# A two-layer graph kernel on one core: part of the search moves into phase one, four dense slices move out of it, and VectorE halves the last four tiles of each group

## The chip, the cores and the metric

The kernel runs on one core of one Trainium2 chip, in one launch. The metric is the device time in microseconds (us), the median of three runs. The profile and the trace come from one profiled execution; its own time stands beside its span in the table below.

## What is computed

There are 25,000 edges from `src` to `dst`, sorted by `dst`, over 100,000 nodes with 32 features. Cut to what matters:

```
h = relu(layernorm(x))
# layer 0, one message for each edge
xs, xv = parts of h[src], h[dst]                # 16 scalars, 16 vectors of 3
hid = sqrt(2) * relu(edge_attr_10 @ W1 / sqrt(10))   # 16 hidden units
w   = (hid @ W2 / 4).reshape(E, 7, 16, 8)       # 7 weight blocks for each edge
s_out, g_out, v_out = tensor product of xs, xv, directions and w
msg = [1.593*tanh(s_out), 1.593*tanh(g_out) * v_out] * edge_weight
x = x + segment_sum(msg, dst)
h = relu(layernorm(x))
# layer 1, attention over the edges, 4 heads
score = (Q[dst] . K[src]) / sqrt(32), softmax over the edges of one receiver
x = x + mean over heads(sum(softmax * V[src])) @ Wout
```

The directions come from `edge_attr_3`.

## The kernel before

**Layout.** The edges lie on 128 partitions with T = 196 columns (tiles) each. Seven tiles are a group (GA = 7), so there are 28 groups (NG). GpSimd gathers the rows of `src` and `dst` (L688), two indirect DMAs a tile.

**Phase one** runs over the 28 groups. For each tile TensorE forms the tensor product of the turned feature stacks with W2 (`product`, L1087 to L1091), and the result is multiplied with the hidden units: by VectorE for tiles 0, 1, 3, 4 and 6 (L1446), by ScalarE for tiles 2 and 5 (L822, 16 instructions a tile). The sum over the 16 hidden units is then done on TensorE, by matmuls with the identity that add up in PSUM (`sum_tiles`, L1096). For the first three tiles VectorE has added one half of the hidden units to the other before (L1439, into `first_half`), so that `sum_first` has 16 matmuls; `sum_rest`, for the last four, has 32. TensorE's order is written out by hand: in group g it forms products 0 and 1, turns the embeddings of group g+1 (`turn_emb`, L1057), forms product 2, sums the last four tiles of group g-1 (`sum_rest`), forms product 3, sums the first three of group g-1, and so on. The outputs go through Tanh on ScalarE (`gates`), become messages, and running sums over the sorted edges are kept in `run`, which is stored to DRAM in four parts. ScalarE copies the turned feature stacks (L810) at the end of a group; the normalization there takes a square root.

**Dense slices.** Beside the edges, each node's row must be normalized and added to the output. This is done in 28 slices of 124 x 29 rows. A slice is loaded into one of two `xin` buffers (L573), goes through sums (L1456), centring, a square with its sum on ScalarE (L782), variance, scaling and addition (L1476), and is stored (L581). Loads and stores are issued by SP in a fixed order: store slice d, then load slice d+2 into the same buffer. 17 slices run in phase one (`SLICE1` gives the groups), two around the crossing (`GAP`), nine in the steps of the search.

**The search.** For each edge the kernel needs the row of the running sums that belongs to its `src`. 14 chunks of 14 tiles are searched: SP spreads the chunk's `src` over all partitions (`spread_src`, L605), VectorE compares it with the first `dst` of each partition (`search_steps`, L1601), TensorE multiplies the result with the `dst` values (L1160 to L1162, three small matmuls a tile, in pairs of tiles over two banks), ScalarE counts with a Sigmoid and an accumulator (`compare`, L912), VectorE decodes the counts into row numbers (`decode`, L1608 to L1623), and GpSimd gathers the 14 rows (L708). Each chunk needs the one before it on all of these. All 14 chunks come behind phase one. The first five surround the crossing, in which the running sums are joined across partitions and `run` is reloaded; the other nine make up a loop (`for j in range(STEPS)`), each step with one dense slice. The first seven steps of the loop also hold one block each of four groups of the normalization of the `dst` rows (`dst_centre`, `dst_variance`, `dst_scale`).

**Phase two** is the attention, again over 28 groups, and ends with the scatters of GpSimd (L715).

Of the kernel before, what the change touches and what calls it, by code (L numbers as in the profile page):

```python
# [13 lines left out]
P = 128  # L14
# [16 lines left out]
def build_gnn(nc, x, src, dst, attr10, attr3, weight, W1, W2, Wq, Wk, Wv, Wout, out):  # L31
# [49 lines left out]
    SLICE1 = {g: d for d, g in enumerate(g for g in range(-1, NG) if g not in (2, 5, 8, 11, 14, 16, 17, 20, 22, 24, 25, 27))}  # L81
# [6 lines left out]
    C1 = 5  # L88
    STEPS = NCHUNK - C1
    D2 = len(SLICE1) + 2  # L90
    PER = -(-(ND - D2) // STEPS)
    assert NBLK * NB == NG and NBLK < STEPS
# [6 lines left out]
    assert all(m in SLICE1 for m in MARKS[1:-1])  # L99
# [7 lines left out]
    with ctx:  # L107
# [67 lines left out]
        at += NR * MOUT * 3  # L175
        assert at <= T * FEAT
# [73 lines left out]
        late = sb("halves_or_steps", [P, CT * P // 2 + 4 * T])  # L250
        first_half = part(late, 0, 2 * FIRST, HID // 2, OG)
# [8 lines left out]
        found_i = sb("found_i", [P, CT], I32)  # L260
        found_pad = sb("found_f", [P, 2, 16])
# [100 lines left out]

        is_last_p = part(small, 0, T)
# [10 lines left out]
        assert at <= 512 and CT <= 16  # L374
# [59 lines left out]
        s_half = sem("first_tiles_halved")  # L434
        s_sumA = sem("first_tiles_summed")
# [32 lines left out]
        s_S = sem("steps_ready")  # L468
        s_diff = sem("differences_ready")
# [71 lines left out]
        def _(sp):  # L541
# [83 lines left out]
            for c in range(1, C1 + 1):  # L625
                sp.wait_ge(s_S, c)
                spread_src(c)
                if c == 1:
                    sp.wait_ge(s_fixd, 16)
                    sp.dma_start(run[:, :, :], rs_rows).then_inc(s_back, 16)  # L630
                if c == 2:
                    store(GAP[0])
                if c == 3:
# [98 lines left out]
        def _(act):  # L732
# [102 lines left out]

            def keep_run(g, b):
# [19 lines left out]
            def group(k, b):  # L856
# [29 lines left out]
                if next1:  # L886
                    turned(g + 1, 1 - b, range(2, NCH))

# [14 lines left out]
            def compare(c, pairs):  # L903
# [3 lines left out]
                for i in pairs:  # L907
                    act.wait_ge(s_diff, c * PAIRS + (i + 1))
# [7 lines left out]
            for c in range(C1):  # L916
                compare(c, range(PAIRS))
                if c < len(GAP):
                    dense_square(GAP[c])
                    dense_deviation(GAP[c])  # L920
# [989 lines left out]
```

## Time and profile before

| | |
|---|---|
| median of three runs | 1339.73 us (1338.28 to 1341.5) |
| profiled execution, its own time | 1338.6 us |
| its span | 1336.8 us |
| TensorE busy | 811.6 us (61%) |
| VectorE busy | 937.5 us (70%) |
| ScalarE busy | 832.8 us (62%) |
| GpSimd busy | 802.2 us (60%) |
| mean granted clock of TensorE | 0.755 of full speed |

Busy times are sums over the whole span, so they say nothing of a single stage; the stages have different limits. "PEld" is the loading of TensorE's weights, which overlaps its matmuls. A number in brackets behind an instruction is the idle time ahead of it with what ended it.

### The profile page before, as it was taken

How to read it: one execution, taken by the hardware profiler on the slowest of the kernel's cores; microseconds unless marked ns; L12 is line 12 of the kernel's file. 1: busy time of each engine (PE TensorE's matmuls, PEld its weight loads, DVE VectorE, ACT ScalarE, POOL GpSimd, SP SyncE). 2: the span in 40 equal slices, each digit the busy share in tenths (PEclk: the TensorE clock that was granted, in tenths of full speed). 3: DMA queues.
4: the chain of work that ended last, by engine and by line, in shares of the span. 5: the costliest groups of instructions: out<-in, count | busy, mean ns of one | idle time of the engine just before them, and what ended most of it. 6: DMA issues, size and time to landing. Idle time of an engine off the chain costs nothing.

```text
span 1336.8 us, 15707 instructions
## 1 busy us (share of the span) xinstructions
PE 811.6 (61%) x4467; PEld 617.6 (46%) x4467; DVE 937.5 (70%) x1754; ACT 832.8 (62%) x2399; POOL 802.2 (60%) x796
## 2 busy tenths in 40 slices
PE   0247878778787877877732213131337877886872
PEld 0135656556575656756611112121226665665652
DVE  5567787776868686686436357483658999998983
ACT  0346786867768686787452337372548777777761
POOL 6676676766666676650045557675755666655664
PEclk9997777777777878778855555555569898999896
DMA  5112121212111021110142133333200000000000
GB/s 123 18 44 51 27 63 24 56 28 86 34 44 40 12 67 39 39 38 1 63 173 77 39 91 107 80 107 77 64 10 7 9 9 9 9 9 9 9 9 7
DMA packets 41914, 60.37 MB, mean 45 GB/s; under 512 B 18705, under 2 KB 32325, under 8 KB 41572
## 3 DMA queue, kind: packets, MB, share of 16 engines
q1 hardware_dynamic: 13464, 46.79, 11.2%
q0 software_dynamic: 25184, 12.32, 6.2%
q8 instruction: 37, 0.61, 0.2%
q10 hardware_dynamic: 3180, 0.26, 0.2%
q14 instruction: 49, 0.40, 0.1%
HBM read 40.33 MB, written 19.37 MB: 45 GB/s over the span
## 4 chain that ended last, share of the span: by engine, by line
PE 30%; ACT 25%; issue 16%; DVE 12%; another core or an unknown queue 9%; DVEq 5%; DMA 2%; SPq 1%; POOL 0%; ACTq 0%; POOLq 0%
PE sums L1096 13%; ACT h1d_or_products L822 5%; ACT below L912 3%; ACT features_or_rows L979 3%; PE tens L1087 2%; PE tens L1091 2%; DVE h1d_or_products L1446 2%; DMA xin<-in_x 1%; ACT L968 1%; PE tens L1200 1%; PE turnB L1229 1%; ACT L951 1%; PE tens L1090 1%; PE turnB L1232 1%
## 5 line engine op out<-in xcount | busy, mean ns | idle before, releaser
L688 POOL DMA_INDIRECT x_rows<-in_x,src_index x196 | 204.7, 1044 | 127.7 <-PE tens L1091 59.1
L715 POOL DMA_INDIRECT out_dram<-agg_or_stacks,scatter_index x196 | 193.6, 988 | 134.1 <-ACT agg_or_stacks L986 79.9
L708 POOL DMA_INDIRECT agg_or_stacks<-run_sums,sum_row_index x196 | 200.7, 1024 | 118.9 <-DVE sum_row_index L1623 59.9
L688 POOL DMA_INDIRECT x_rows<-in_x,dst_index x196 | 198.4, 1012 | 61.8 <-issue 59.3
L1446 DVE TENSOR_TENSOR h1d_or_products<-tens,hid 128x768 f32<-128x768 f32 x140 | 131.4, 953 | 125.5 <-PE tens L1091 98.6
L1096 PE MATMUL sums<-h1d_or_products,ident 128*128 128x192 f32 x896 | 212.8, 413 | 3.3 <-DVE h1d_or_products L1446 3.3
L1096 PEld LDWEIGHTS sums<-h1d_or_products,ident 128*128 128x128 f32 x896 | 204.5, 254 | 6.6 <-DVE h1d_or_products L1446 3.5
L822 ACT ACTIVATE h1d_or_products<-tens,hid 128x48 f32<-128x48 f32 x896 | 175.9, 335 | 11.7 <-remote 9.0
L1160 PE MATMUL sums<-one_column,halves_or_steps 128*128 128x1 f16 x112 | 22.1, 197 | 173.9 <-DVE halves_or_steps L1601 75.4
L1160 PEld LDWEIGHTS sums<-one_column,halves_or_steps 128*128 128x128 f16 x112 | 14.1, 126 | 195.0 <-DVE halves_or_steps L1601 75.1
L912 ACT ACTIVATE below<-sums,bias_of_src 128x196 bf16<-128x196 f32 x112 | 46.5, 420 | 82.6 <-remote 41.9
L979 ACT ACTIVATE features_or_rows<-stack_turned,is_last 128x132 f32<-128x132 f32 x196 | 86.1, 523 | 4.8 <-DVE stack_turned L1772 2.8
L782 ACT ACTIVATE dsqr<-dcen 124x928 f32<-124x928 f32 x28 | 27.3, 975 | 91.7 <-issue 70.7
L1200 PE MATMUL tens<-gbd,features_or_rows 128*128 128x512 f32 x56 | 39.8, 799 | 61.0 <-ACT features_or_rows L959 60.2
L1608 DVE CAST found_i<-counts_greater 128x14 int32<-128x14 f32 x14 | 2.4, 171 | 95.4 <-ACT below L912 88.5
L1096 PE MATMUL sums<-halves_or_steps,ident 128*128 128x144 f32 x448 | 65.6, 297 | 5.0 <-issue 4.9
L1087 PE MATMUL tens<-w_of_scalars,stack_turned 96*128 96x384 f16 x98 | 38.5, 392 | 48.5 <-ACT h1d_or_products L822 18.4
L912 ACT ACTIVATE below<-turnB,bias_of_src 128x196 bf16<-128x196 f32 x84 | 34.8, 421 | 52.9 <-remote 39.9
L1087 PE MATMUL tens<-w_of_scalars,agg_or_stacks 96*128 96x384 f16 x98 | 39.0, 398 | 46.4 <-ACT h1d_or_products L822 23.4
L1229 PE MATMUL turnB<-features_or_rows,ident 128*128 128x132 f32 x448 | 58.2, 284 | 10.4 <-ACT features_or_rows L979 10.4
L1772 DVE TENSOR_TENSOR_SCAN stack_turned<-run,tens 128x1024 f32<-128x1024 f32 x28 | 63.3, 2261 | 0.0
L1096 PEld LDWEIGHTS sums<-halves_or_steps,ident 128*128 128x128 f32 x448 | 58.2, 193 | 8.4 <-issue 6.5
(331 smaller groups left out, 2340.4 us busy)
## 6 DMA issues: line engine op xcount, KB each, us to landing
src_everywhere<-src_by_columns SPq DMA_DIRECT2D x14, 896.0 KB
xin<-in_x SPq DMA_DIRECT2D x27, 449.5 KB
out_dram<-xin SPq DMA_DIRECT2D x27, 449.5 KB
x_rows<-in_x,src_index POOLq DMA_INDIRECT x196
x_rows<-in_x,dst_index POOLq DMA_INDIRECT x196
run<-run_sums SPq DMA_DIRECT2D x1, 3136.0 KB
agg_or_stacks<-run_sums,sum_row_index POOLq DMA_INDIRECT x196
out_dram<-agg_or_stacks,scatter_index POOLq DMA_INDIRECT x196
```

The costliest lines, as they stand in the source:

```text
L688: nc.gpsimd.indirect_dma_start(xs[:, t, side, :], None, x, bass.IndirectOffsetOnAxis(ap=idx[:, t:t + 1], axis=0)).then_inc(s_gath[g % LEAD ...
L708: nc.gpsimd.indirect_dma_start(aggr[:, t, :], None, rs, bass.IndirectOffsetOnAxis(ap=ridx[:, t:t + 1], axis=0)).then_inc(s_rsg[t // GA], 16)
L715: nc.gpsimd.indirect_dma_start(out, bass.IndirectOffsetOnAxis(ap=sidx[:, t:t + 1], axis=0), aggr[:, t, :], None, bounds_check=N - 1, oob_i ...
L822: last = nc.scalar.activation(prod[:, 2 * t:2 * t + 2, j, :], bank[:, :, j * OG:(j + 1) * OG], ACT.Copy, scale=hid[:, b, t, j:j + 1])
L912: last = nc.scalar.activation(below[:, t % 4], bank[:, j * T:(j + 1) * T], ACT.Sigmoid, bias=of[:, t:t + 1], scale=256.0, accum_out=to[:, ...
L979: last = nc.scalar.activation(head_rows[:, t, :], numer[:, b, :, 1 + t], ACT.Copy, scale=last_of_first[:, g * GA + t:g * GA + t + 1])
L1087: nc.tensor.matmul(bank[:, 0:HID * OG], stackT[b][:, TURNS * t, :], w_s[:].rearrange("c j o -> c (j o)"), start=True, stop=True)
L1096: mm = nc.tensor.matmul(sums[:, a * OUTS:b * OUTS].rearrange("p (c o) -> p c o", o=OG), ident[:], terms[:, :, j, :], start=(j == 0), stop= ...
L1200: nc.tensor.matmul(bank[:, 0:4 * P], rowsT[:, b, 0, at], w[:, :, :].rearrange("p t e -> p (t e)"), start=True, stop=True)
L1229: nc.tensor.matmul(head_sum, ident[:], head_rows[:, t, :], start=(t == 0), stop=(t == GA))
L1446: v.tensor_tensor(prod[:, 2 * t:2 * t + 2], tens[(b + t) % 2][:, :].rearrange("p (a c) -> p a c", a=2)[:, :, 0:HID * OG].rearrange("p a (j ...
L1772: v.tensor_tensor_scan(numer[:, b, 0:HF].rearrange("p n t -> p (n t)"), decay[:, b, 0:HF].rearrange("p n t -> p (n t)"), terms.rearrange(" ...
```

## The change

**Search.** The first two chunks (28 tiles, `S1 = 2`) are searched in phase one, one tile a group: `search_early(g)` at the end of group g on TensorE and `count_early(g)` at the end of it on ScalarE. They use a free part of the bank `small`, in which `turn_emb` and `hidden_product` write too; so `turn_emb(n)` now waits for the count of group n-2. VectorE makes the steps of the two chunks in groups 0 and 14, and decodes all 28 rows at once (`decode_early`) at the crossing. SP spreads the next chunks in groups 1 and 15. The crossing comes ahead of the search of chunk 2 on TensorE.

**Dense slices.** 13 slices in phase one, in every second group; two around the crossing; 13 in the loop. The loop now has seven steps of one chunk each; the first six hold two slices, the last one. ScalarE does the square of the second slice behind eight of a chunk's 14 compares. The last decoding comes inside the loop's end instead of behind the first source rows.

**Sums.** `halve_rest(g-1)` on VectorE, behind its second multiplication of group g, adds one half of the hidden units of the last four tiles to the other, in place; `sum_rest` has 16 matmuls instead of 32, in every group (`DRAIN = NG`). `first_half` moves into another buffer, since `late` now holds the steps of the search.

The diff, cut to its core:

```diff
-    SLICE1 = {g: d for d, g in enumerate(g for g in range(-1, NG) if g not in (2, 5, 8, 11, 14, 16, 17, 20, 22, 24, 25, 27))}
+    SLICE1 = {g: d for d, g in enumerate(range(-1, NG - 4, 2))}
-    C1 = 5
+    S1 = NG // CT
+    C1 = S1 + 5
-    PER = -(-(ND - D2) // STEPS)
+    PER = -(-(ND - D2) // NBLK)
+    DRAIN = NG
+    SPREADS = (1, CT + 1)
+        early_in = small[:, P + GA * HID:P + GA * HID + T]
+        early_parts = small[:, P + GA * HID + T:P + GA * HID + T + S1 * CT]
...
# SP
-            for g, d in SLICE1.items():
-                store(d)
-                load(d + 2)
+            for g in range(-1, NG):
+                if g in SLICE1:
+                    store(SLICE1[g])
+                    load(SLICE1[g] + 2)
+                if g in SPREADS:
+                    c = SPREADS.index(g) + 1
+                    sp.wait_ge(s_S, c)
+                    spread_src(c)
-            for j in range(STEPS):
+            for j in range(NBLK):
...
# ScalarE
+            def count_early(t):
+                act.wait_ge(s_diff1, t + 1)
+                nc.scalar.activation(below[:, t % 4], early_in, ACT.Sigmoid, bias=bias_q[:, t:t + 1], scale=256.0,
+                                     accum_out=greater[:, t:t + 1]).then_inc(s_cnt1, 1)
                 if next1:
                     turned(g + 1, 1 - b, range(2, NCH))
+                count_early(g)
-            for j in range(STEPS):
-                for i, d in enumerate(slices_of(j)):
+            for j in range(NBLK):
+                first, *more = slices_of(j)
+                dense_square(first)
+                dst_square(j)
+                dense_deviation(first)
+                dst_deviation(j)
+                compare(C1 + j, range(4))
+                for d in more:
                     dense_square(d)
-                    if i == 0 and j < NBLK:
-                        dst_square(j)
                     dense_deviation(d)
-                if j < NBLK:
-                    dst_deviation(j)
-                compare(C1 + j, range(PAIRS))
+                compare(C1 + j, range(4, PAIRS))
...
# TensorE
             def turn_emb(n):
                 pe.wait_ge(s_embB, n + 1)
                 if past(n, 0):
                     pe.wait_ge(s_embS, n)
+                if past(n, 1):
+                    pe.wait_ge(s_cnt1, n - 1)
-                sum_tiles(prod[:, 2 * FIRST:], HID, FIRST, GA).then_inc(s_sumB, 1)
+                n = HID
+                if g >= NG - DRAIN:
+                    pe.wait_ge(s_rest, g - (NG - DRAIN) + 1)
+                    n = HID // 2
+                sum_tiles(prod[:, 2 * FIRST:], n, FIRST, GA).then_inc(s_sumB, 1)
+            def search_early(t):
+                pe.wait_ge(s_S, t // CT + 1)
+                pe.wait_ge(s_hid, min(t + 2, NG))
+                of = steps[:, t % CT * P:(t % CT + 1) * P]
+                nc.tensor.matmul(early_parts[:, t:t + 1], of, one_col[:], start=True, stop=True)
+                nc.tensor.matmul(early_in, of, dhi[:], start=True, stop=False)
+                nc.tensor.matmul(early_in, of, dlo[:], start=False, stop=True).then_inc(s_diff1, 1)
                 product(g, b, 6)
                 if more:
                     turn_units(g + 1, 1 - b, range(2, NCH))
+                search_early(g)
-            search(0, range(PAIRS))
             cross(FEAT, 0)
-            for c in range(1, C1):
-                search(c, range(PAIRS))
-
-            for c in range(C1, NCHUNK):
+            search(S1, range(PAIRS))
+            for c in range(S1 + 1, NCHUNK):
                 search(c, range(PAIRS))
...
# VectorE
+            def halve_rest(g):
+                v.drain()
+                dve.wait_ge(s_tact, (g + 1) * NACT)
+                rest = prod[:, 2 * FIRST:]
+                v.tensor_tensor(rest[:, :, 0:HID // 2, :], rest[:, :, 0:HID // 2, :], rest[:, :, HID // 2:, :], ALU.add
+                                ).then_inc(s_rest, 1)
                 multiply(g, b, 0)
                 multiply(g, b, 1)
+                if g % CT == 0:
+                    search_steps(g // CT)
+                if past(g, max(NG - DRAIN, 0)):
+                    halve_rest(g - 1)
+            halve_rest(NG - 1)
+            search_steps(S1)
-            search_steps(0)
+            take_early()
-            decode(0)
-            search_steps(1)
+            decode(S1)
+            search_steps(S1 + 1)
-            for j in range(STEPS):
-                for i, d in enumerate(slices_of(j)):
+            for j in range(NBLK):
+                first, *more = slices_of(j)
+                dense_sums(first, dsum_p)
+                v.drain()
+                dense_centre(first, dsum_p)
+                dst_centre(j)
+                if past(j, 0):
+                    dst_scale(j - 1)
+                    decode(C1 + j - 1)
+                search_steps(C1 + j)
+                dense_variance(first)
+                dst_variance(j)
+                dense_scale(first, drec_p)
+                dense_add(first)
+                for d in more:
                     dense_sums(d, dsum_p)
                     v.drain()
                     dense_centre(d, dsum_p)
...
                     dense_variance(d)
...
                     dense_scale(d, drec_p)
                     dense_add(d)
+            decode(NCHUNK - 1)
+            dst_scale(NBLK - 1)
...
-            decode(NCHUNK - 1)
```

## Rows read from the trace of the kernel before

**Rows 1.** Busy time by stretch (us busy, instructions; clock, DMA share, GB/s).

```profile
135.00:616.00 481.00, 380.63 (x2141) 295.14 (x2141) 361.00 (x609) 360.57 (x1109) 316.32 (x306) 0.77 0.18 41
...
663.00:771.40 108.40, 29.37 (x214) 17.91 (x214) 52.59 (x110) 40.73 (x151) 54.39 (x55) 0.54 0.28 93
771.40:979.80 208.40, 54.44 (x382) 32.87 (x382) 119.03 (x190) 106.08 (x314) 135.79 (x130) 0.50 0.32 84
979.80:1336.80 357.00, 254.99 (x1240) 201.94 (x1240) 299.04 (x622) 247.64 (x584) 207.77 (x211) 0.87 0.04 9
```

**Rows 2.** Timeline of ScalarE, 574 to 593 us (start, us, operation, idle before).

```profile
574.12 3.14 ACT L822 ACTIVATE h1d_or_products<-tens,hid 128x48 f32<-128x48 f32 x16
...
580.55 0.90 ACT L810 COPY agg_or_stacks<-turnA 96x896 f16<-96x896 f16 x1
...
592.44 0.68 ACT L822 ACTIVATE h1d_or_products<-tens,hid 128x48 f32<-128x48 f32 x3
```

**Rows 3.** Timeline of TensorE, 574 to 593 us.

```profile
577.40 0.48 PE L1087 MATMUL tens<-w_of_scalars,agg_or_stacks 96*128 96x384 f16 x1 [2.07 <-ACT h1d_or_products L822]
...
579.11 0.43 PE L1057 MATMUL small<-ident,emb_of_group 128*70 128x128 f32 x1
...
580.29 6.73 PE L1096 MATMUL sums<-h1d_or_products,ident 128*128 128x192 f32 x32
```

**Rows 4.** Timeline of all engines, 508 to 525 us.

```profile
508.94 3.18 ACT L822 ACTIVATE h1d_or_products<-tens,hid 128x48 f32<-128x48 f32 x16 [0.19 <-PE tens L1091]
...
516.43 7.92 PE L1096 MATMUL sums<-h1d_or_products,ident 128*128 128x192 f32 x32
```

**Rows 5.** Timeline of ScalarE, 522 to 532 us.

```profile
528.11 0.98 ACT L782 ACTIVATE dsqr<-dcen 124x928 f32<-124x928 f32 x1 [5.41 <-issue]
529.11 1.28 ACT L834 ACT_TABLE_LOAD   x1
...
531.59 0.69 ACT L822 ACTIVATE h1d_or_products<-tens,hid 128x48 f32<-128x48 f32 x3
```

**Rows 6.** Stretches with granted clock, matmuls of line 1096 alone.

```profile
580.20:582.90 2.70, 2.60 (x8) 2.61 (x9) 0.50 0.09 12
582.90:587.10 4.20, 4.12 (x26) 3.83 (x24) 1.00 0.13 23
```

**Rows 7.** Groups of instructions by line (count, busy us, mean ns).

```profile
L1439 DVE TENSOR_TENSOR halves_or_steps<-h1d_or_products 128x1152 f32<-128x1152 f32 x28 | 38.1, 1360 | 4.4 <-issue 4.3
...
L912 ACT ACTIVATE below<-sums,bias_of_src 128x196 bf16<-128x196 f32 x112 | 46.5, 420 | 82.6 <-remote 41.9 <-PE sums L1162 17.6 <-issue 12.7
...
L912 ACT ACTIVATION_READ_ACCUMULATOR below<-sums,bias_of_src 128x1 f32 x112 | 22.0, 196 | 0.0
```

**Rows 8.** Timeline of ScalarE, 666 to 669 us.

```profile
666.64 1.28 ACT L912 ACT_TABLE_LOAD   x1
```

**Rows 9.** Timeline of the SP queue, 755 to 960 us.

```profile
810.13 0.26 SPq L581 DMA_DIRECT2D out_dram<-xin  x1
819.23 0.26 SPq L573 DMA_DIRECT2D xin<-in_x  x1
```

**Rows 10.** Timeline of VectorE, 800 to 850 us.

```profile
804.29 1.15 DVE L1601 TENSOR_SCALAR halves_or_steps<-src_everywhere,first_dst 128x1792 f16<-128x1792 f32 x1
...
810.02 1.12 DVE L1456 TENSOR_REDUCE small<-xin 124x29 f32<-124x928 f32 x1
...
823.60 1.12 DVE L1476 TENSOR_TENSOR xin<-xin,dcen 124x928 f32<-124x928 f32 x1
829.28 1.13 DVE L1456 TENSOR_REDUCE small<-xin 124x29 f32<-124x928 f32 x1 [4.55 <-DMA xin<-in_x]
...
838.03 1.29 DVE L1601 TENSOR_SCALAR halves_or_steps<-src_everywhere,first_dst 128x1792 f16<-128x1792 f32 x1
```

**Rows 11.** Waits: who for whom (total us, times, longest us).

```profile
DVE found_i L1608 <- ACT below L912: 88.5, 6, 25.3
ACT below L912 <- remote: 81.8, 15, 12.0
```

More of the change, by code:

```diff
@@ L98, in build_gnn @@
     MARKS = (0, 10, 18, NG - 2, NG)
-    assert all(m in SLICE1 for m in MARKS[1:-1])
+    SPREADS = (1, CT + 1)
+    assert len(SPREADS) == S1
     LEAD1 = 4
@@ L175, in build_gnn @@
         at += NR * MOUT * 3
+        first_half = part(agg, at, 2 * FIRST, HID // 2, OG)
+        at += 2 * FIRST * (HID // 2) * OG
         assert at <= T * FEAT
@@ L246, in build_gnn @@
         numer = part(turned_area, 0, 2, HEADS * F1, GA + 1)
-        late = sb("halves_or_steps", [P, CT * P // 2 + 4 * T])
-        first_half = part(late, 0, 2 * FIRST, HID // 2, OG)
+        late = sb("steps_and_stats", [P, CT * P // 2 + 4 * T])
         vb = sb("src_everywhere", [P, CT * P])
@@ L373, in build_gnn @@
         at += BW
-        assert at <= 512 and CT <= 16
+        assert at <= 512
         terms = tens[1][:, :].rearrange("p (n t) -> p n t", t=GA + 1)
@@ L622, in _ @@
             store_runs(len(MARKS) - 2)
-            for c in range(1, C1 + 1):
+            for c in range(S1 + 1, C1 + 1):
                 sp.wait_ge(s_S, c)
                 spread_src(c)
-                if c == 1:
+                if c == S1 + 1:
                     sp.wait_ge(s_fixd, 16)
                     sp.dma_start(run[:, :, :], rs_rows).then_inc(s_back, 16)
-                if c == 2:
+                if c == S1 + 2:
                     store(GAP[0])
-                if c == 3:
+                if c == S1 + 3:
                     load(GAP[0] + 2)
@@ L914, in compare @@
                     last.then_inc(s_cnt, 1)
-            for c in range(C1):
+            for c in range(S1, C1):
                 compare(c, range(PAIRS))
-                if c < len(GAP):
-                    dense_square(GAP[c])
-                    dense_deviation(GAP[c])
+                if c - S1 < len(GAP):
+                    dense_square(GAP[c - S1])
+                    dense_deviation(GAP[c - S1])
             def dst_square(j):
@@ L1151, in search @@
                 for i in pairs:
-                    if i == 0 and past(c, 0):
-                        pe.wait_ge(s_cnt, c * PAIRS)
-                    elif i > 1 or past(c, 0):
-                        pe.wait_ge(s_cnt, c * PAIRS + (i - 1))
+                    if i == 0 and past(c, S1):
+                        pe.wait_ge(s_cnt, (c - S1) * PAIRS)
+                    elif i > 1 or past(c, S1):
+                        pe.wait_ge(s_cnt, (c - S1) * PAIRS + (i - 1))
                     bank = found_in[i % 2]
@@ L1539, in messages, with search_steps @@
                                      msgT.rearrange("p f t -> p (f t)"), 0.0, ALU.mult, ALU.add).then_inc(s_run, 1)
+            def search_steps(c):
+                dve.wait_ge(s_vb, (c + 1) * 16)
+                if past(c, S1):
+                    dve.wait_ge(s_diff, (c - S1) * PAIRS)
+                elif past(c, 0):
+                    dve.wait_ge(s_diff1, c * CT)
+                v.tensor_scalar(steps[:], vb[:], first_dst[:, 0:1], None, ALU.is_ge).then_inc(s_S, 1)
             dve.wait_ge(s_w2, 16 * N_STACKS)
```

69 lines of the change are left out of this document (35 added, 34 removed).

## The prediction

> **What bounds the kernel now.** I read the stretches first [rows 1]. Phase one takes about 600 of 1336.8 us, the search stretch (663 to 979.8 us) 317 and phase two 357. In steady phase one VectorE is busy for 361 of 481 us, ScalarE for 361, TensorE for 381 and GpSimd for 316: nothing is full, so a chain through several engines sets the pace. The 481 us hold 23 groups, 20.9 us each. In the search stretch VectorE is busy for little more than half of the time and TensorE for a quarter; there waits rule. Phase two is nearly full on VectorE (299 of 357 us), and the diff leaves its body alone.
>
> The second view is the timeline of one group change, 23 to 24 [rows 2, 3]. I count from the end of ScalarE's last multiplication of a group, 574.12 + 3.14 = 577.26. ScalarE ends its last copy of turned units at 580.55 + 0.90 = 581.45 (+4.2). TensorE doesn't wait for that: it turns the next embeddings at 579.11 (+1.85), forms product 2 and starts the 32 sums of the last four tiles at 580.29 (+3.0), which end at 587.02 (+9.8). The next last multiplication starts at 592.44, 5.4 us behind the sums. In group 20 they end at 516.43 + 7.92 = 524.35 [rows 4], 12.2 us behind a last multiplication that ended at 508.94 + 3.18 = 512.12. I take the middle of the two groups, +11.0. In a group with a dense slice the square of the slice and the table load for Tanh stand ahead of the gates, and the next last multiplication starts at 531.59, 7.2 us behind the sums [rows 5].
>
> The third view is VectorE beside the transfer queue in the search stretch [rows 9, 10]. The fourth is the sum of waits [rows 11].
>
> **The sum of the last four tiles.** It goes from 32 matmuls to 16, in all 28 groups. The eight of them before 582.9 took 2.6 us at granted clock 0.50 (1.2 GHz), the others 4.1 us, 0.17 each, at 1.00 (2.4 GHz) [rows 6]. So 16 cost 5.5 us at the low clock with the slower first one, 2.9 us at the high one. TensorE had been busy since 577.40 when the clock rose at 582.9, that is 5.5 us [rows 3, 6]. Now the busy stretch begins later (next part), some 1.2 us ahead of the sums, and they last 5.5 us: nearly all of them come ahead of the rise. I take 5.0, bounds 2.9 and 5.5. The Trainium skill (TensorE: Matmul & The Clock Gate, HAM oscillation) speaks against this edit too: bursts parted by waits pay the throttled clock again each time. By its rule all 16 run throttled, 5.5 us; by half of the row at hand it would be 3.4. The trace agrees with the rule, by the clocks above.
>
> VectorE's new addition is 1536 elements wide. The addition of 1152 takes 1.36 us [rows 7]; by width 1.8. It stands behind VectorE's second multiplication, so it ends near +4.8, and the sums could start there.
>
> **The wait that the search brings.** Each group now searches one tile. On TensorE these are three small matmuls behind the last turned units, in a pause: nothing. On ScalarE it is one Sigmoid of 196 columns, 0.42 and 0.20 us [rows 7], and Sigmoid needs its own table, 1.28 us [rows 8], since a square root came before. ScalarE does this behind its last copy, so it ends near 4.2 + 1.9 = +6.1. turn_emb of the next group waits for the count of the group before, because both use the same PSUM bank. Queued behind it on TensorE are product 2 and the sums. So the turning moves from +1.85 to +6.2, and the sums, 1.2 us behind it, from +3.0 to +7.4. They end at 7.4 + 5.0 = +12.4, against +11.0: 1.4 us later, for 26 groups 36. Late next is the multiplication of tile 2 on ScalarE, from about +4.4 to +7.6, but it then ends near +10.7, ahead of +12.4. VectorE has 1.8 us more, which the pause ahead of its tile 3 takes up.
>
> **The table of Tanh.** Its load stands in the chain of dense groups [rows 5]. With Sigmoid's table in place it may fall away: 12 groups by 1.28 are 15 us. Bounds: 0 and -15. The row of before shows a load from Tanh to Sigmoid [rows 8], not the way back; Relu and Square run behind either table without a load, so that one table serves several functions, and I take -15. The Trainium skill (ScalarE: Activation LUTs, Table sets) lists tanh with sigmoid as well as with exp, which would make it -15; the trace of before shows neither.
>
> **Four dense slices fewer in phase one.** 17 become 13. A group with a slice was 2.2 us longer than one without (7.2 against 5.4 here, more in others): -9.
>
> Phase one: +36 - 15 - 9 = +12, bounds -30 and +30. The last sum has no group behind it and costs nothing.
>
> **The opening of the search stretch.** Two chunks of 14 are gone ahead of it, so chunk 2 does what chunk 0 did. The chain through the crossing runs no longer behind a search: -1. Its search now follows the crossing and ends some 6 us later, beside the reload of the running sums: nothing. But 28 gathers are ready at once and GpSimd issues without a break for longer. ScalarE's waits for TensorE in L912 that the view puts down to an unknown queue sum to 82 us, and VectorE waits 88.5 us for counts [rows 11]. In the timeline the long ones lie late in unbroken runs of gathers. The longest single wait of VectorE for counts is 25.3 us [rows 11], and it stands in this stretch; it may go or come twice. I take +3, bounds -25 and +25.
>
> **The steps with dense slices.** Before, nine steps of one chunk and one slice; now seven steps, six with two slices and the last with one. A slice's buffer must be stored and loaded again: store at 810.13, load at 819.23, data used at 829.28 [rows 9, 10], 19.1 us. The work from the sums of a slice to its end, with the dst block, the last chunk's decoding and the next steps between, took 823.60 + 1.12 - 810.02 = 14.7 us. With one slice a step, two steps share that circle: 804.29 to 838.03, two chunks in 33.7 us. Now the first slice of each step always uses the same buffer, so a step can't be shorter than about 19.1 + 14.7 = 33.8 us, for one chunk. The second slice (sums, centring, variance, scaling and addition at 1.1 us each, and their waits: some 8 us) fits inside. The first step is 31 (it decodes and scales nothing, 2.8 us), then five of 33.7 are 168, and the last step about 32 (9.3 to its steps, 1.2 for them, 4.8 until ScalarE may compare, 14 compares of 0.42 or 6.3, decoding and scaling 3.5, the clearing of buffers and the first source rows 6.8): 231 us, against 208.4 [rows 1]. That is +23. A load that nothing disturbs would save up to 3 us a step (-18); waits of L912 longer than the 11 us of slack add up to 10. Of the two more table loads a step (2.6 us) nothing is seen for the same slack.
>
> Gathers end earlier relative to the last decoding, but phase two begins behind the search on TensorE and behind the last scaling of dst rows; so attention doesn't start earlier. It is unchanged: 0.
>
> **The sum.** +12 - 1 + 3 + 23 = +37. The profiled execution took 1338.6 us, 1.1 below the median of 1339.7; 1338.6 + 37 = 1375.6, and I say 1375. Less than 0.2% (2.7 us) can't be told from no change here.
>
> **The rivals.**
> The forecast, 1361 to 1387: 0.50.
> The clock stays high. If TensorE's smaller pauses kept it at 2.4 GHz, the sums would take 2.9 us and end at +10.3, 0.7 ahead of before: 26 groups give -18 instead of +36, and the sum is -17, 1321 us, faster. It decides from an end at +11.0: there the 36 us are gone, the sum is +1, and what is left is no change; that takes 12 of 16 matmuls at the high clock. For it: search matmuls fill a pause. Against: the clock was 0.50 in the stretch before 582.9, although TensorE's last pause before it was only 2.07 us [rows 3, 6], and the new pause is nearer 4. 0.08.
> The waits of the opening vanish: -25 instead of +3, 1347 us. For it: two chunks fewer have to be compared here. Against: the gathers run on. 0.10, of which a fifth ends below 1342.
> The transfers go faster than I take them (load beside nothing: -18): 1357. 0.14.
> Tanh's load stays, by a compiler that loads it all the same: +15, 1390. 0.10.
> Stalls grow in phase one or in the steps, since ScalarE and TensorE now wait for each other in every group: 1 us a group more, 1401. 0.08.
>
> Range 1343 to 1405: it leaves out the clock case and the ends. Chances from the same cases: faster 0.10, within 0.2% 0.05, slower 0.85.
>
> **What would show it.** Right: turn_emb near 6 us behind ScalarE's last multiplication and waiting for L912's counterpart; the 16 sums near 5 us, mostly at granted clock 0.50; a table load for Sigmoid in each group and none for Tanh; steps of the search 33 to 34 us apart with VectorE waiting for xin; phase two still 357 us. Wrong: if the sums start at +5, if phase one is over 30 us shorter, or if the steps come in under 28 us.

## The result and the profile after

The changed kernel took 1403.31 us (median of 10 runs, 1398.16 to 1405.87), the kernel before beside it 1339.42. The ratio is 1.0473, with a 95% interval of 1.0448 to 1.0499: 64 us slower. The prediction said 1375 and 1343 to 1405. The sign is right and the time lies just inside the range, but the loss is 1.8 times the one that was forecast. The profiled execution has a span of 1404.5 us, 67.7 more than before.

The stretches of the changed kernel, cut at ScalarE's last multiplication of phase one (666.6), the first step with two slices (823.4) and the last decoding (1032.0):

```profile
135.00:630.00 495.00, 314.20 (x1839) 232.60 (x1838) 388.61 (x619) 373.09 (x1149) 338.52 (x306) 0.73 0.18 40
666.60:823.40 156.80, 38.29 (x246) 25.84 (x246) 57.93 (x120) 40.64 (x155) 84.79 (x87) 0.52 0.23 72
823.40:1032.00 208.60, 41.20 (x294) 25.06 (x294) 129.64 (x181) 106.94 (x269) 101.38 (x94) 0.50 0.28 86
1032.00:1404.50 372.50, 258.50 (x1244) 204.40 (x1244) 305.64 (x635) 250.46 (x588) 212.38 (x216) 0.87 0.04 9
```

In the kernel before the last multiplication ended at 651.7, the opening from there to the steps took 771.4 - 651.7 = 119.7 us, and the steps and phase two are in [rows 1]. The opening of the kernel before:

```profile
651.70:771.40 119.70, 39.11 (x262) 27.44 (x262) 54.07 (x112) 41.60 (x153) 54.39 (x55) 0.56 0.27 91
```

So phase one ends 14.9 us later, the opening is 37.1 us longer, the steps are as long as before (208.6 against 208.4), and what follows is 15.5 us longer: 67.7 in sum. Phase one came out as forecast. The opening is the surprise. TensorE, VectorE and ScalarE have at most 4 us more to do there than before (VectorE 57.9 us against 54.1). Only GpSimd has clearly more (84.8 us against 54.4, as more gathers fall into the stretch), and it is the only one that is more than half busy.

A group change of phase one, ScalarE and then TensorE. The last multiplication ends at 587.97:

```profile
584.85 3.12 ACT L838 ACTIVATE h1d_or_products<-tens,hid 128x48 f32<-128x48 f32 x16
...
592.18 1.28 ACT L855 ACT_TABLE_LOAD   x1
593.47 0.42 ACT L855 ACTIVATE below<-small,bias_of_src 128x196 bf16<-128x196 f32 x1
```

```profile
594.13 0.40 PE L1084 MATMUL small<-ident,emb_of_group 128*70 128x128 f32 x1 [3.01 <-ACT below L855]
...
595.21 3.99 PE L1123 MATMUL sums<-h1d_or_products,ident 128*128 128x192 f32 x16
```

The embeddings are turned at +6.16 where they were turned at +1.85 [rows 3], and they wait for the count (L855). The sums start at +7.24. This is the wait that the prediction described.

The opening of the search stretch. First ScalarE, then TensorE, then GpSimd, then two rows of the sums of waits:

```profile
738.64 0.42 ACT L935 ACTIVATE below<-sums,bias_of_src 128x196 bf16<-128x196 f32 x1 [11.47 <-PE turnB L1202]
...
754.75 0.42 ACT L935 ACTIVATE below<-turnB,bias_of_src 128x196 bf16<-128x196 f32 x1 [15.19 <-remote]
...
768.74 0.42 ACT L935 ACTIVATE below<-sums,bias_of_src 128x196 bf16<-128x196 f32 x1 [13.07 <-remote]
```

```profile
736.90 0.37 PE L1202 MATMUL turnB<-dst_steps_low,steps_and_stats 128*128 128x196 f16 x1
739.62 0.19 PE L1200 MATMUL sums<-one_column,steps_and_stats 128*128 128x1 f16 x1 [2.34 <-issue]
```

```profile
692.45 0.97 POOL L724 DMA_INDIRECT agg_or_stacks<-run_sums,sum_row_index  x1 [1.41 <-DMA run_sums<-fixrow,first_row_index]
...
762.94 0.94 POOL L724 DMA_INDIRECT agg_or_stacks<-run_sums,sum_row_index  x1 [0.30 <-issue]
777.39 1.60 POOL L724 DMA_INDIRECT agg_or_stacks<-run_sums,sum_row_index  x1 [13.50 <-DVE sum_row_index L1695]
```

```profile
DVE found_i L1679 <- ACT below L935: 67.4, 4, 34.4
...
ACT below L935 <- remote: 37.3, 5, 15.2
```

The count at 754.75 reads the bank `turnB`, whose last matmul began at 736.90 and took 0.37 us. ScalarE had nothing else to do from 739.56 on. It starts 15.2 us after that, and the profile puts the wait down to an unknown queue ("remote"). The same happens again until 768.74. Meanwhile GpSimd issues 56 gathers without a pause, from 692.45 to 763.9. VectorE, which must decode what ScalarE counts, waits 34.4 us in one piece. A count is called late here when it starts more than 1.5 us after its matmuls and after ScalarE was free. Over the five chunks of the opening the late counts add up to about 70 us (the expectations below say 72), in the five chunks of the opening before to about 38 us.

### The profile page after: what moved, and what is told of

Its sections match the earlier page's. It is cut to its first block, busy times and chain, and to the rows that moved or that the text cites. A ratio compares the mean times of both kernels' runs of the same rounds, so it can differ in the third digit from the quotient of the medians.

```text
span 1404.5 us, 14886 instructions
## 1 busy us (share of the span) xinstructions
PE 726.0 (52%) x4019; PEld 539.2 (38%) x4019; DVE 983.9 (70%) x1774; ACT 846.6 (60%) x2404; POOL 825.2 (59%) x796
## 4 chain that ended last, share of the span: by engine, by line
ACT 25%; DVE 22%; issue 16%; PE 15%; DVEq 7%; another core or an unknown queue 7%; DMA 5%; POOL 1%; SPq 0%; ACTq 0%; POOLq 0%
ACT h1d_or_products L838 6%; PE sums L1123 5%; ACT features_or_rows L1004 4%; DMA xin<-in_x 3%; DVE h1d_or_products L1490 2%; DVE h1d_or_products L1483 2%; ACT below L935 2%; DVEq L1874 2%; ACT L993 2%; DMA out_dram<-xin 1%; ACT agg_or_stacks L826 1%; ACT stack_turned L826 1%; ACT L855 1%; ACT L793 1%
## 5 line engine op out<-in xcount | busy, mean ns | idle before, releaser
L704 POOL DMA_INDIRECT x_rows<-in_x,src_index x196 | 208.3, 1063 | 115.3 <-issue 47.2
L704 POOL DMA_INDIRECT x_rows<-in_x,dst_index x196 | 217.2, 1108 | 63.3 <-issue 61.5
L1123 PE MATMUL sums<-h1d_or_products,ident 128*128 128x192 f32 x448 | 136.8, 491 | 10.9 <-DVE h1d_or_products L1483 10.2
L1200 PE MATMUL sums<-one_column,steps_and_stats 128*128 128x1 f16 x96 | 19.1, 199 | 237.9 <-DVE steps_and_stats L1592 136.4
L1123 PEld LDWEIGHTS sums<-h1d_or_products,ident 128*128 128x128 f32 x448 | 127.9, 309 | 14.7 <-issue 12.6
L1200 PEld LDWEIGHTS sums<-one_column,steps_and_stats 128*128 128x128 f16 x96 | 12.3, 128 | 256.2 <-DVE steps_and_stats L1592 140.1
L935 ACT ACTIVATE below<-sums,bias_of_src 128x196 bf16<-128x196 f32 x96 | 39.8, 419 | 65.8 <-PE sums L1202 19.6
L1237 PE MATMUL tens<-gbd,features_or_rows 128*128 128x512 f32 x56 | 38.4, 773 | 61.6 <-ACT features_or_rows L984 56.1
L1084 PE MATMUL small<-ident,emb_of_group 128*70 128x128 f32 x28 | 11.2, 400 | 103.6 <-ACT below L855 86.2
L1114 PE MATMUL tens<-w_of_scalars,stack_turned 96*128 96x384 f16 x98 | 38.3, 391 | 48.4 <-ACT h1d_or_products L838 25.6
L1266 PEld LDWEIGHTS turnB<-features_or_rows,ident 128*128 128x128 f32 x448 | 58.0, 205 | 13.1 <-ACT features_or_rows L1004 12.3
L1123 PE MATMUL sums<-agg_or_stacks,ident 128*128 128x144 f32 x448 | 62.6, 294 | 0.0
L1123 PEld LDWEIGHTS sums<-agg_or_stacks,ident 128*128 128x128 f32 x448 | 56.9, 191 | 1.8
```

The lines of the kernel that those rows point to most:

```text
L704: nc.gpsimd.indirect_dma_start(xs[:, t, side, :], None, x, bass.IndirectOffsetOnAxis(ap=idx[:, t:t + 1], axis=0)).then_inc(s_gath[g % LEAD ...
L935: last = nc.scalar.activation(below[:, t % 4], bank[:, j * T:(j + 1) * T], ACT.Sigmoid, bias=of[:, t:t + 1], scale=256.0, accum_out=to[:, ...
L1114: nc.tensor.matmul(bank[:, 0:HID * OG], stackT[b][:, TURNS * t, :], w_s[:].rearrange("c j o -> c (j o)"), start=True, stop=True)
L1123: mm = nc.tensor.matmul(sums[:, a * OUTS:b * OUTS].rearrange("p (c o) -> p c o", o=OG), ident[:], terms[:, :, j, :], start=(j == 0), stop= ...
L1237: nc.tensor.matmul(bank[:, 0:4 * P], rowsT[:, b, 0, at], w[:, :, :].rearrange("p t e -> p (t e)"), start=True, stop=True)
L1266: nc.tensor.matmul(head_sum, ident[:], head_rows[:, t, :], start=(t == 0), stop=(t == GA))
```

## The experiments

The experiments were run in three batches, and beside them the kernel before took 1323.74, 1342.85 and 1325.34 us. Kernels are therefore compared by their ratio to the kernel before in the same batch, and stretches by the traces. The traces differ from batch to batch as well: the end of phase one, in kernels whose phase one is the same, was 651.7, 652.0 and 642.4 us with the code of the kernel before and 666.6, 657.8, 663.1 and 660.1 with that of the changed kernel. The mean period of a group differs by up to 0.4 us in such kernels. A difference of that size between two traces of different batches says nothing.

### Gathers held back by four chunks

```diff
                 if i == 0:
                     pool.wait_ge(s_ridx, c + 1)
+                    if c + 4 < NCHUNK:
+                        pool.wait_ge(s_cnt, (c + 4 - S1 + 1) * PAIRS)
```

> Only GpSimd's order of waits changes: before it gathers the rows of chunk c it also waits until chunk c+4 is counted, so the opening of the search stretch holds no long unbroken run of gathers. First theory (ScalarE's waits for finished matmuls come from long unbroken runs of gathers): the 72 us by which the counts of the opening start late shrink to under 25, the opening (from ScalarE's last multiplication to the first step with two slices, 157 us) falls to about 115, and the time to about 1360. Rival (the waits come from SP's transfers or from the crossing's own chain): the opening stays within 5 us of 157, and the time is 1400 or more, since the last gathers come later.

Ratio 1.0566 (1.053 to 1.0602), slower than the changed kernel. Yet the stretches say more than the sum:

```profile
657.80:766.20 108.40, 37.89 (x246) 25.70 (x246) 56.90 (x120) 40.39 (x154) 31.20 (x32) 0.55 0.28 96
...
974.20:1400.60 426.40, 267.51 (x1244) 206.72 (x1244) 304.20 (x634) 252.07 (x588) 260.02 (x266) 0.81 0.05 10
```

The opening fell from 156.8 to 108.4 us, as the first theory had it. The late counts fell to about 23 us, and 21 of them lie in or just behind the one run of 28 gathers (721 to 757 us). But what follows the last decoding grew from 372.5 to 426.4 us. There, 70 gathers were left over and ran in one piece beside the first groups of attention, from 973.0 to 1060.6. ScalarE in that stretch:

```profile
1022.04 0.37 ACT L985 COPY features_or_rows<-turnA 128x256 f32<-128x256 f32 x1 [25.64 <-remote]
...
1071.21 0.35 ACT L1013 COPY agg_or_stacks<-turnB 128x224 f32<-128x224 f32 x1 [40.63 <-remote]
```

Other lines, another phase, the same kind of wait, and longer. Not all of this idle time is lateness of a signal. The matmul that the first one waits for ended at 997.1, so it came 24.9 us late. For the second the matmul itself ended only at 1045.66, and 25.6 us are left. TensorE, too, was slowed there: from 1034.6 on its matmuls stood 2 to 3 us apart. So the first theory is not one of the search: waits for TensorE in another phase are held up too while GpSimd issues indirect DMAs in one long run.

### Sums in 32 matmuls again

```diff
-    DRAIN = NG
+    DRAIN = 0
...
-            halve_rest(NG - 1)
             search_steps(S1)
```

> The changed kernel with DRAIN = 0: VectorE adds no halves of the last four tiles and TensorE sums them in 32 matmuls again. First theory (the halving shortens the chain, the turning of embeddings is what delays it): the sums start where they do now, near +7.2 us behind ScalarE's last multiplication, last 7.6 us instead of 4.8 and end near +14.8; 2.6 us a group more, some 65 in all, 1468. Rival (VectorE is the bound of phase one now, so its 1.76 us a group are what the edit costs): no more than 1403, down to 1355.

Ratio 1.0968 (1.0931 to 1.1005), 0.0495 above the changed kernel: 66 us, where 65 were expected. One group's sums, and the turning ahead of the next ones:

```profile
594.60 7.88 PE L1123 MATMUL sums<-h1d_or_products,ident 128*128 128x192 f32 x32
...
617.12 0.40 PE L1084 MATMUL small<-ident,emb_of_group 128*70 128x128 f32 x1 [3.31 <-ACT below L855]
```

The sums start at +7.25 as before the edit and end at +15.3 instead of +12.2 (medians of 22 groups). Once the turning is late, the halving shortens the chain one for one. The rival (VectorE bounds phase one) is out. Within the batch the traces say the same: phase one ends at 719.5 here and at 657.8 in the kernel with gathers held back, whose phase one is that of the changed kernel.

### The early count ahead of the square root

```diff
# ScalarE
                 multiply(g, b, BY_ACT[1])
+                count_early(g)
...
                     turned(g + 1, 1 - b, range(2, NCH))
-                count_early(g)
# TensorE
                 product(g, b, 5)
+                search_early(g)
...
-                search_early(g)
```

> The changed kernel with the early search one place earlier on both engines: TensorE searches the tile behind product 5 and ScalarE counts it right behind its last multiplication, ahead of the square root and of the last turned units. First theory (turn_emb's wait for the count is what makes the sums start late): the turning of embeddings goes back from +6.1 to about +1.9 us, the sums start near +4.8, held by the halving, and the period falls by 2.4 us, 63 in all; Tanh's table load comes back in the 12 groups with a slice, 15 us: 1355. Rival (something else in the chain of ScalarE holds the group): the turning comes back to +1.9, but phase one gains less than 15 us: 1390 to 1405.

Ratio 1.0446 (1.0408 to 1.0484): 0.003 better, near the rival. TensorE:

```profile
599.58 0.40 PE L1084 MATMUL small<-ident,emb_of_group 128*70 128x128 f32 x1
602.52 3.74 PE L1123 MATMUL sums<-h1d_or_products,ident 128*128 128x192 f32 x12 [1.30 <-DVE h1d_or_products L1483]
```

The turning came back to +2.3 and the sums now wait for the halving, as expected; they end at +10.6. But the next last multiplication starts 7.2 us behind them, where the changed kernel has 6.2: ScalarE's last copy went from +4.2 to +5.9, and Tanh's table loads are back. The mean period is 20.9 us, against 21.5 in the changed kernel and 21.2 with the same phase one in this batch. So phase one gained 7 to 14 us and not 48. Moving the wait of `turn_emb` alone wasn't tried.

### The halving alone

```diff
 # added to the kernel before
                 multiply(g, b, 1)
+                if past(g, 0):
+                    halve_rest(g - 1)
...
-                sum_tiles(prod[:, 2 * FIRST:], HID, FIRST, GA).then_inc(s_sumB, 1)
+                pe.wait_ge(s_rest, g + 1)
+                sum_tiles(prod[:, 2 * FIRST:], HID // 2, FIRST, GA).then_inc(s_sumB, 1)
```

> The kernel before with one part of the change alone: VectorE halves the last four tiles in every group and TensorE sums them in 16 matmuls. First theory (in the chain, 16 matmuls against 32 and a start at +4.8 instead of +3.0): the sums end near +9.6 us behind ScalarE's last multiplication instead of +10.85; 1.2 us a group, 32 in all, 1307. Rival (VectorE's 1.76 us a group land on the chain): 1340 or more.

Ratio 1.0054 (1.0029 to 1.0079): slower by 7 us, where 32 us were expected to be gained.

```profile
574.21 0.43 PE L1058 MATMUL small<-ident,emb_of_group 128*70 128x128 f32 x1
...
577.27 4.29 PE L1097 MATMUL sums<-h1d_or_products,ident 128*128 128x192 f32 x16 [1.88 <-DVE h1d_or_products L1448]
```

The sums wait 1.9 us for VectorE, start at +4.9 and end at +10.2 instead of +10.85, and the next last multiplication stands 7.3 us behind them instead of 6.6. What the end gained, the rest lost: the mean period is 20.7 against 20.85 us, which is within the spread of traces from different batches. One batch holds both codes with the wait for landing (below): there phase one ends at 649.3 us with the halving and at 642.4 without. In which stretch the 7 us of this run are lost isn't shown. Beside attention's first groups ScalarE also has a wait of 20.9 us for TensorE during gathers, and whether the halving has to do with that stays open.

### Gathers let in by portions

```diff
+            PACE = {0: (s_ridx, 2), 10: (s_ridx, 3), 20: (s_ridx, 4), ..., 180: (s_ridx, 14)}
             for t in range(T):
...
+                if t in PACE:
+                    pool.wait_ge(*PACE[t])
```

> The changed kernel with GpSimd's gathers of running sums let in by portions: 10 for each decoding of the opening, 20 for each step, 16 behind the last; no gather is left for the time beside attention but these 16. First theory (the waits for TensorE grow with the length of an unbroken run of gathers, in the search as in the first groups of attention): the late counts of the opening fall from 72 us to under 35 and the opening from 157 to about 120 us; phase two doesn't grow as it did with a lag of four chunks; ratio to before about 1.02. Rival (gathers cost the same waits wherever they stand, and moving them only moves the loss, as the lag of four chunks seemed to show): ratio 1.045 to 1.06.

Ratio 1.0241 (1.0187 to 1.0296), with runs of 20 gathers and one of 36 at the end. The late counts of the opening fell to about 26 us, the opening to 114.9 us, the stretch behind the last decoding was 378.9 us instead of 372.5. Half of the whole loss is gone, though no engine does less work.

The same idea in the kernel before, by 9 and 14, with the last 28 gathers by sevens behind the first output rows of attention:

> The kernel before with the same idea: 9 gathers for each decoding of the opening, 14 for each step, 11 behind the last, and 28 by sevens beside the first groups of attention. First theory: the waits of L912 (135 us late in sum, about 98 of them beyond table loads) fall to about half, and the ratio is 0.97 to 0.985. Rival (the steps are set by the circle of store and load, and the gathers that are left over delay attention by as much): 1.00 to 1.02.

Ratio 1.0041 (1.0005 to 1.0078). The first theory missed in both of its numbers. The portions were let in faster than GpSimd issued them, so that runs of 28, 42, 28 and 25 gathers remained, and the late counts of the whole search fell only from about 110 to about 74 us. What was gained was lost behind it. Attention began 20 us earlier (its first long scan at 974.2 instead of 993.8), but then the scatters were behind, and 28 of them ran in one piece from 1027 to 1063, right behind the last seven gathers. VectorE and ScalarE:

```profile
1067.66 1.78 DVE L1782 TENSOR_TENSOR dsqr<-stack_turned,small 128x896 f32<-128x896 f32 x1 [33.95 <-remote]
1067.66 0.35 ACT L989 COPY agg_or_stacks<-turnB 128x224 f32<-128x224 f32 x1 [38.66 <-remote]
```

The matmul that both wait for had ended at 1028.6. Scatters do what gathers do, and VectorE is held up as ScalarE is.

### Three edits together

The early count ahead of the square root, the portions, and `decode(NCHUNK - 1)` behind `source_rows(1, 1)`, where it stands in the kernel before.

> The changed kernel with three edits: the early count right behind ScalarE's last multiplication, the gathers let in by portions, and the last decoding behind the first source rows, as in the kernel before. First theory: the three gains add, 1.0473 - 0.005 (count) - 0.03 (portions) - 0.005 (decoding): ratio about 1.005. Rival (the remaining 14 to 20 us of phase two come from elsewhere and the portions hold the gathers back too far): 1.03 or more.

Ratio 1.0172 (1.0121 to 1.0224), half way between the first theory and the rival. Next to the portions alone the other two edits brought 0.007.

### The early count, without the halving

The count ahead of the square root together with `DRAIN = 0`.

> The changed kernel with the early count moved as before and no halving of the last four tiles (32 matmuls again). First theory (with the wait of turn_emb gone, the halving only trades a later start, +5.3, for fewer matmuls): the sums start near +3.1, last 7.7 us and end near +10.8 where they ended at +10.6; phase one within 5 us of the kernel with the early count alone, ratio 1.04 to 1.05. Rival (halving shortens the chain by 2.5 us a group here as it did in the changed kernel): ratio 1.08 or more.

Ratio 1.0372 (1.0315 to 1.0429), against 1.0446 with the halving. The sums start at +3.5, last 7.6 us and end at +11.4; the mean period is 20.98 against 20.91 us with the halving, no difference that two batches could show. So the halving is worth 66 us behind the late turning and nothing without it, if it isn't a small loss.

### Waiting until seven gathers have landed

```diff
                 ).then_inc(s_rsg[t // GA], 16)
+                if t % GA == GA - 1:
+                    pool.wait_ge(s_rsg[t // GA], 16 * GA)
```

> The kernel before with one more wait: behind each seven gathers of running sums GpSimd waits until they have landed. First theory (an unbroken run of indirect DMAs holds up TensorE's signals, and a short pause in which the queue empties clears them): no count of the search is more than about 4 us late, the search stretch and the opening shorten by 30 to 50 us together, and the ratio is 0.965 to 0.98. Rival (a short pause isn't enough, the delay goes with the share of time that GpSimd issues): the late counts stay, 1.00 or more, since GpSimd now also loses the time of the pauses.

> The changed kernel with the same wait for landing. First theory: its opening falls from 157 to about 105 us and phase two, which grew by 15 us, gets back the 6 to 7 us of them that were a wait for TensorE; ratio to before 1.005 to 1.015, so that about 45 of the 64 us which the change lost lay in these waits, and the rest is phase one. Rival (short pauses aren't enough): 1.045.

The changed kernel came to 1.0171 (1.012 to 1.0222), 40 us less than without the wait and a little above the 1.005 to 1.015 of the first theory. Its opening fell further than forecast, but the rest didn't get back its 6 to 7 us. Opening, steps and rest:

```profile
660.10:749.70 89.60, 37.75 (x246) 25.67 (x246) 57.69 (x120) 40.27 (x154) 41.17 (x40) 0.56 0.32 109
749.70:962.20 212.50, 41.20 (x294) 25.05 (x294) 131.02 (x183) 107.17 (x269) 122.54 (x122) 0.51 0.31 91
962.20:1338.80 376.60, 260.18 (x1244) 203.50 (x1244) 305.11 (x635) 251.49 (x588) 229.09 (x234) 0.85 0.05 9
```

The kernel before came to 0.9987 (0.9956 to 1.0017), no difference, where the first theory said 0.965 to 0.98. Yet the stretches moved most of all:

```profile
642.40:730.70 88.30, 39.32 (x262) 27.53 (x262) 54.41 (x111) 41.31 (x154) 39.21 (x39) 0.56 0.35 121
730.70:878.80 148.10, 53.77 (x382) 32.73 (x382) 119.05 (x190) 106.37 (x314) 73.70 (x69) 0.51 0.42 112
878.80:1323.70 444.90, 266.17 (x1240) 206.72 (x1240) 297.85 (x622) 248.90 (x583) 280.37 (x288) 0.80 0.05 10
```

A pause of about 2 us (1.5 at the least) after each seventh gather is enough in the search: in the kernel before not one count is more than 3 us late, the opening falls from 119.7 to 88.3 us and the nine steps from 208.4 to 148.1. Attention starts its scans at 892.6 instead of 993.8. And all of the 90 us is lost again behind it. The gathers end at 1009, 12 us later than before, and then 70 scatters are due and run in one piece. GpSimd, and ScalarE behind it:

```profile
1011.37 1.02 POOL L717 DMA_INDIRECT out_dram<-agg_or_stacks,scatter_index  x1 [2.34 <-DMA agg_or_stacks<-run_sums,sum_row_index]
...
1100.59 0.98 POOL L717 DMA_INDIRECT out_dram<-agg_or_stacks,scatter_index  x1 [0.30 <-issue]
```

```profile
1109.77 0.35 ACT L988 COPY agg_or_stacks<-turnB 128x224 f32<-128x224 f32 x1 [56.10 <-remote]
```

The last matmul that this copy waits for ended at 1069.6: the signal is 40.2 us late, and the rest of the 56.1 is the slow TensorE ahead of it. The long scans of two neighbouring groups stand at 1022.0 and 1079.9, where a group takes 11.2 us.

There is a second bound here, which the run doesn't take apart from the first. In GpSimd's program all gathers stand ahead of all scatters. So its first scatter comes at 1011.4 where the kernel before has it at 1009.6, though attention starts 101 us earlier: until then it can store nothing. A wait for landing behind each seven scatters as well, or scatters between the gathers, is the next kernel to build; neither was tried.

> The changed kernel with the early count right behind the last multiplication, 32 matmuls again, the last decoding behind the first source rows, and the wait for landing. First theory: ratio 0.985 to 1.00. Rival (the seven steps with two slices are a floor that the kernel before doesn't have): over 1.00.

Ratio 1.012 (1.005 to 1.0189): the rival. Its seven steps take 215.8 us where the nine of the kernel before take 148.1.

> The kernel before with the halving of the last four tiles and the wait for landing. First theory (the halving gains 0.15 us a group and was lost in other waits of phase two when alone): 3 to 6 us faster than the kernel before with the wait for landing alone. Rival (the halving is worth nothing): within 3 us of it, or slower.

Ratio 1.0032 (1.0002 to 1.0062) against 0.9987, in the same batch (1328.96 against 1323.16 us): the rival. The halving gains nothing here either, it rather loses some 6 us.

No kernel of the study is clearly faster than the kernel before.

## Why the prediction was right, and where it was not

**Phase one: right, also in the terms that can be read one by one.** Forecast +12 us, measured +14.9; the two other batches that hold both codes of phase one have +11.1 and +17.7. The turning was expected at +6.2 and came at +6.16; the sums at +7.4 and came at +7.24 (median); they were to last 5.0 us and lasted 4.8; their end was to be +12.4 and was +12.2. With sums that end 1.35 us later than the +10.85 of before, 26 groups make +35, where +36 was forecast. The 20 us from there down to 14.9 are left for the table loads and the slices, forecast at 24. Tanh's 27 table loads (12 of them in groups with a slice) are gone; how much of the 20 is theirs no run shows. The 16 matmuls do run mostly at the low clock: of 420 distances between them in all groups, 343 are longer than 0.25 us. By the rule that the prediction cited from the Trainium skill (TensorE: Matmul & The Clock Gate, HAM oscillation) the sums would have taken 5.5 us; the trace lies between that and the 3.4 us from half of the row, and nearer to the rule: the granted clock was 0.60 on average within these sums.

**The opening: the step that failed.** "I take +3, bounds -25 and +25" was mis-sized; the stretch grew by 37.1 us. The prediction named the cause (28 gathers ready at once, long waits late in unbroken runs) and priced it by one wait of 25.3 us "that may go or come twice". But the wait isn't a constant that comes or not: in longer runs there are more of them, and most of them longer. Runs of 14, 28 and 42 gathers in the kernel before had longest waits of 5, 12 and 12 us; the run of 56 had 15 and 13 in a row, a run of 70 gathers 41 and a run of 70 scatters 56. The number of DMAs alone doesn't set it: 28 scatters right behind 7 gathers gave 39 us. With a wait for landing the opening of the changed kernel is 89.6 us and that of the kernel before 88.3. So all of the 37 us, and 30 more that were there before, go with GpSimd's unbroken runs; this is shown, by two kernels that differ from their parents in nothing but GpSimd's pauses. How the runs hold up the waits isn't shown.

**The steps: too high by 13 us, and hiding something.** Forecast 231 us up to the end of the first source rows; they end at 1041.0, so it was 217.6. The circle of store and load was the right bound. These are its rows, SP and then VectorE:

```profile
866.91 0.26 SPq L592 DMA_DIRECT2D out_dram<-xin  x1
876.04 0.26 SPq L584 DMA_DIRECT2D xin<-in_x  x1
```

```profile
852.32 1.13 DVE L1500 TENSOR_REDUCE small<-xin 124x29 f32<-124x928 f32 x1 [9.03 <-DMA xin<-in_x]
...
883.96 1.13 DVE L1500 TENSOR_REDUCE small<-xin 124x29 f32<-124x928 f32 x1 [9.15 <-DMA xin<-in_x]
```

The work took 866.91 - 852.32 = 14.6 us (14.7 forecast), store and load 883.96 - 866.91 = 17.05 (19.1 forecast): a step is 31.6 us and not 33.7. That is the rival "the transfers go faster", priced at up to 3 us a step and worth 2.1. The price against the kernel before was wrong for another reason: its 208.4 us held 60 us of waits for TensorE. Without these, nine steps with one slice take 148.1 us and seven with two take 212.5. The change costs 64 us in this stretch, and the waits hid it. In the whole time that doesn't show, since the kernel with the short steps loses it again behind them (444.9 us against 376.6). A step of 31.6 us with 14 gathers (19 us) leaves GpSimd a pause by itself, the shorter steps before did not.

**Phase two: 0 forecast, +6.5 measured** from the first source rows on. VectorE, in the changed kernel:

```profile
1047.32 1.09 DVE L1858 TENSOR_TENSOR dcen<-tens,agg_or_stacks 128x896 f32<-128x896 f32 x1 [5.99 <-PE tens L1239]
...
1059.55 1.09 DVE L1858 TENSOR_TENSOR dcen<-tens,agg_or_stacks 128x896 f32<-128x896 f32 x1 [7.09 <-remote]
```

The last 28 gathers end at 1055.3, and 4 us behind them VectorE gets its signal, 7.1 us behind the matmul that it waits for. It looks like the same wait once more, but that is read from the trace and not shown: with the wait for landing this stretch didn't get shorter (376.6 us against 372.5), and there a run of 21 scatters brought a wait of 15.8 us.

**The sum**: +14.9, +37.1, +9.2 (217.6 - 208.4) and +6.5 make 67.7. The rival "stalls grow in phase one or in the steps", 1401 us, came nearest in time and was wrong in place. That 1403 us lie inside the range is in part luck: the opening alone was under-priced by 35 us, more than its bound of +25 allowed, and the 13 us too many for the steps made up for some of it.

## What to carry to other kernels

Look at how long GpSimd issues indirect DMAs without a pause, and try a short one (here about 2 us after seven) wherever other engines wait for TensorE; then look at what the later gathers do to the scatters. When a trace holds waits for an unknown queue, price a new stretch without them as well as with them: here they hid 64 us between the steps of the two kernels. A cut in a chain is worth what the next engine in it lets through: the halving was worth 66 us, nothing, or a small loss, by what stood beside it.

## What the runs showed of the hardware

While GpSimd issued indirect DMAs in one run, ScalarE and VectorE started up to 40 us behind the matmul that they waited for (70 scatters; 39 us in 28 scatters behind 7 gathers, 26 in 70 gathers, 15 in 56 gathers). The long delays came late in a run, and none ended more than 11 us behind its last DMA. In the search they were gone with pauses of about 2 us for the landing of each seven; beside attention signals up to 7 us late remained with these pauses. Signals the other way came in time in the same stretches. In 690 to 1032 us of the changed kernel 35 search matmuls stood behind a pause of 0.7 us or more, and each began 0.06 us behind the end of an instruction of ScalarE or VectorE. VectorE's decoding began 0.03 us behind the count in the same way. The transfers themselves were few (33 GB/s in 738 to 778 us of the changed kernel). In the 70 scatters, and in the 70 gathers of the first experiment, TensorE slowed down too: its matmuls stood up to 2.8 us apart, with nothing awaited that the profile names. Here are three from the 70 scatters:

```profile
1055.05 0.35 PE L1234 MATMUL turnB<-dsqr,ident 128*128 128x224 f32 x1 [0.54 <-issue]
1057.85 0.35 PE L1234 MATMUL turnB<-dsqr,ident 128*128 128x224 f32 x1 [2.45 <-issue]
1060.66 0.53 PE L1236 MATMUL turnB<-h1d_or_products,ident 128*128 128x224 f32 x1 [2.46 <-issue]
```

This fits a path that TensorE's signals share with what GpSimd writes for its DMAs, with too little room for both; that is argued only. Which path it is, stays open.
